# Four transformer layers on one core: collecting and normalising inside the experts' block, attention groups loaded during the projection

### Which function is being tuned?

```python
x = x + _L0_xattn_ref(_layernorm(x), ctx, ctx, mask, ...)  # 16 heads of 16, masked scores set to 1e-11
x = x + _L0_ffn_ref(_layernorm(x), ...)    # a small attention, then top 2 of 8 experts, 256 -> 512 -> 256
x = x + _L1_xattn_ref(_layernorm(x), ...)  # 16 heads of 64, causal
x = x + _L1_ffn_ref(_layernorm(x), ...)    # top 2 of 8 experts with capacity 256, 256 -> 1024 -> 256, + bias
x = x + _L2_xattn_ref(_layernorm(x), ...)  # similarity attention with the context
x = x + _L2_ffn_ref(_layernorm(x), ...)    # top 2 of 16 gated experts of 128, and a shared one
x = x + _L3_xattn_ref(_layernorm(x), ...)  # 16 heads of 16, no mask
x = x + _L3_ffn_ref(_layernorm(x), ...)    # mixtures of 12 matrices, top 3
```

### Which lines change?

`combine` and the normalisation after it become a class, `Collect`, whose parts run at the end of the experts' block: SyncE and ScalarE each read one of the two results per token as soon as all are stored, ScalarE scales the first by its weight, GpSimd adds it to `x`, VectorE adds the second and normalises, by groups of four tiles, and TensorE and ScalarE transpose a group while the next is summed. The bias of L1's experts is added to `x` between VectorE's copies in the experts' loop. TensorE reads a tile's expert once, behind the up-projection of the tile before. In the attentions with heads of 16, v's stores move from GpSimd's queue to SyncE's, and the loads of the first four groups are issued from SyncE within the projection, one half of a group per job from the seventh job on; in L0 the selector rows are loaded within `masks16`. L3's attention has no `layernorm` of its own any more, and a block `load` issues its weights. The normalised rows, their transpose and the context stay in tensors of the whole kernel, and the context is read once in place of three times.

```diff
+AHEAD = 4
+
+
+def take_half(queue, n, half, taken, scratch):
+
+    qs, ks, vs, s_q, s_v = taken
+    qp, kp, vp = scratch
+    b, g, i = n // NG, n % NG, n % AHEAD
+    buf, src, order = ((qs, qp, Q_PARTS), (ks, kp, K_PARTS))[half]
+    for r, part in enumerate(order):
+        queue.dma_start(buf[r * HD:(r + 1) * HD, i, :, :],
+                        src[part, g * GH * HD:(g + 1) * GH * HD, b * S:(b + 1) * S].rearrange("(h d) n -> d h n", h=GH)
+                        ).then_inc(s_q[i], 16)
+
+
+def take_v(queue, n, taken, scratch):
+
+    qs, ks, vs, s_q, s_v = taken
+    b, g, i = n // NG, n % NG, n % AHEAD
+    queue.dma_start(vs[:, i, :, :], scratch[2][b * S:(b + 1) * S, g * P:(g + 1) * P].rearrange("(t p) n -> p t n", p=P)
+                    ).then_inc(s_v[i], 16)
+
...
         @block.sync
         def _(sp):
             for j, (k, hb, b) in enumerate(JOBS):
+                sp.wait_ge(s_vt, j + 1)
+                sp.dma_start(vp[j * P:(j + 1) * P, :], vt[:, j % R, :, :].rearrange("p h d -> p (h d)")
+                             ).then_inc(s_vo[j % R], 16)
                 sp.wait_ge(s_low, j + 1)
                 dst = (qp, kp)[k][:, hb * P:(hb + 1) * P, b * S:(b + 1) * S].rearrange("a p n -> p a n")
                 sp.dma_start(dst, parts[:, j % R, :, :]).then_inc(s_out[j % R], 16)
+                if j == R + 2:
+
+                    for i in range(R):
+                        sp.wait_ge(s_out[i], 16)
+                        sp.wait_ge(s_vo[i], 16)
+                if R + 2 <= j < R + 2 + 2 * AHEAD:
+                    n, half = (j - R - 2) // 2, (j - R - 2) % 2
+                    take_half(sp, n, half, taken, scratch)
+                    if half:
+                        take_v(sp, n, taken, scratch)
             for i in range(R):
                 sp.wait_ge(s_out[i], 16 * (len(JOBS) // R))
                 sp.wait_ge(s_vo[i], 16 * (NT // R))
...
         @block.gpsimd
         def _(pool):
             for j in range(len(JOBS)):
-                pool.wait_ge(s_vt, j + 1)
-                pool.dma_start(vp[j * P:(j + 1) * P, :], vt[:, j % R, :, :].rearrange("p h d -> p (h d)")
-                               ).then_inc(s_vo[j % R], 16)
                 pool.wait_ge(s_mid, j + 1)
                 nc.gpsimd.tensor_tensor(parts[:, j % R, 2, :], rest[:, j % R, :], parts[:, j % R, 1, :],
...
+            sp.wait_ge(s_cast, 1)
+            sp.dma_start(sel_head, selb[:, :, :]).then_inc(s_selected, 16)
+            sp.wait_ge(s_selected, 16)
+            for i in range(AHEAD):
+                sp.dma_start(ks[KR:KR + MR, i, :, :], sel_head).then_inc(s_hd, 16)
...
         @block.sync
         def _(sp):
-            sp.wait_ge(selected, 16)
-            for i in range(R):
-                sp.dma_start(ks[KR:KR + MR, i, :, :], sel_head).then_inc(s_hd, 16)
-            for n in range(N):
-                b, g = n // NG, n % NG
-                if n >= R:
-                    sp.wait_ge(s_sk, 16 * (n - R + 1))
-                for buf, src, order in ((qs, qp, Q_PARTS), (ks, kp, K_PARTS)):
-                    for i, a in enumerate(order):
-                        sp.dma_start(buf[i * HD:(i + 1) * HD, n % R, :, :],
-                                     src[a, g * GH * HD:(g + 1) * GH * HD, b * S:(b + 1) * S]
-                                     .rearrange("(h d) n -> d h n", h=GH)).then_inc(s_q[n % R], 16)
-                if n >= R:
-                    sp.wait_ge(s_pv, 2 * (n - R + 1))
-                sp.dma_start(vs[:, n % R, :, :], vp[b * S:(b + 1) * S, g * P:(g + 1) * P]
-                             .rearrange("(t p) n -> p t n", p=P)).then_inc(s_v[n % R], 16)
+            for n in range(R, N):
+                sp.wait_ge(s_sk, 16 * (n - R + 1))
+                take_half(sp, n, 0, taken, scratch)
+                take_half(sp, n, 1, taken, scratch)
+                sp.wait_ge(s_pv, 2 * (n - R + 1))
+                take_v(sp, n, taken, scratch)
...
+        def all_put(queue):
+            for i in range(RY):
+                queue.wait_ge(s_st[i], 16 * ((N - i + RY - 1) // RY))
...
+            all_put(sp)
+            collect.load(sp, 0)
...
@@ -1293,11 +1325,15 @@
                 if written is not None and j + R < N:
                     gather(j + R)
                 put(j)
-            for i in range(RY):
-                pool.wait_ge(s_st[i], 16 * ((N - i + RY - 1) // RY))
+            collect.first(nc, pool)
 
         @block.tensor
         def _(pe):
+            expert = {}
+
+            def look_up(j):
+                expert[j] = pe.value_load(expert_of[0:1, j:j + 1], min_val=0, max_val=E - 1)
...
@@ -1310,9 +1346,9 @@
                 pe.wait_ge(s_xt, j + 1)
                 if j >= 2:
                     pe.wait_ge(s_h, j - 1)
-                e = pe.value_load(expert_of[0:1, j:j + 1], min_val=0, max_val=E - 1)
+                e = expert[j]
...
                 pe.wait_ge(s_ht, j + 1)
                 if j >= 2:
                     pe.wait_ge(s_y, j - 1)
-                e = pe.value_load(expert_of[0:1, j:j + 1], min_val=0, max_val=E - 1)
+                e = expert.pop(j)
...
+            look_up(0)
...
                 if UP <= s < N + UP:
                     go_up(s - UP)
+                    if s - UP + 1 < N:
+                        look_up(s - UP + 1)
                 if HIDDEN <= s < N + HIDDEN:
                     turn_hidden(s - HIDDEN)
                 if s >= DOWN:
                     go_down(s - DOWN)
+            pe.wait_ge(s_h, N)
+            collect.tensor(nc, pe)
...
+            all_put(act)
+            collect.load(act, 1)
+            collect.scalar(nc, act)
...
+            collect.vector(nc, dve)
...
+class Collect:
...
+    def load(self, queue, k):
+        for g in range(B):
+            queue.dma_start(self.y[k][:, g * QT:(g + 1) * QT, :], rows(self.ys[k * T + g * S:k * T + (g + 1) * S, :])
+                            ).then_inc(self.s_y[k][g], 16)
+
+    def first(self, nc, pool):
+        for t in range(NT):
+            pool.wait_ge(self.s_scaled, t + 1)
+            nc.gpsimd.tensor_tensor(self.x[:, t, :], self.x[:, t, :], self.y[0][:, t, :], ALU.add).then_inc(self.s_first, 1)
+
+    def vector(self, nc, dve):
+        own = InOrder(dve, self.s_own)
+
+        def normalize(g):
+            r = slice(g * QT, (g + 1) * QT)
+            dve.wait_ge(self.s_std, g + 1)
+            own.after(nc.vector.reciprocal(self.rstd[:, r], self.std[:, r]))
+            for t in range(g * QT, (g + 1) * QT):
+                nc.vector.tensor_scalar(self.xn[:, t, :], self.x[:, t, :], self.mv[:, t, 0:1], self.rstd[:, t:t + 1],
+                                        ALU.subtract, ALU.mult).then_inc(self.s_norm, 1)
+
+        for g in range(B):
+            dve.wait_ge(self.s_y[1][g], 16)
+            for t in range(g * QT, (g + 1) * QT):
+                dve.wait_ge(self.s_first, t + 1)
+                nc.vector.scalar_tensor_tensor(self.x[:, t, :], self.y[1][:, t, :], self.wk[:, t, 1:2], self.x[:, t, :],
+                                               ALU.mult, ALU.add).then_inc(self.s_x, 1)
+            for t in range(g * QT, (g + 1) * QT):
+                dve.wait_ge(self.s_x, t + 1)
+                last = nc.vector.bn_stats(self.stats[:, t, :], self.x[:, t, :])
+            own.after(last)
+            for t in range(g * QT, (g + 1) * QT):
+                last = nc.vector.bn_aggr(self.mv[:, t, :], self.stats[:, t, :])
+            own.after(last)
+            r = slice(g * QT, (g + 1) * QT)
+            nc.vector.tensor_scalar(self.ve[:, r], self.mv[:, r, 1], EPS, None, ALU.add).then_inc(self.s_var, 1)
+            if g >= 1:
+                normalize(g - 1)
+        normalize(B - 1)
+
+    def tensor(self, nc, pe):
+        for n in range(B * DC):
+            g, c = n // DC, n % DC
+            if c == 0:
+                pe.wait_ge(self.s_norm, QT * (g + 1))
+            if n >= 2:
+                pe.wait_ge(self.s_ev, n - 1)
+            for i in range(QT):
+                last = nc.tensor.transpose(self.banks[n % 2][:, i * P:(i + 1) * P],
+                                           self.xn[:, g * QT + i, c * P:(c + 1) * P], self.ident[:, :])
+            last.then_inc(self.s_tr, 1)
+
+    def scalar(self, nc, act):
+        def turned(g):
+            for n in range(g * DC, (g + 1) * DC):
+                act.wait_ge(self.s_tr, n + 1)
+                nc.scalar.activation(self.xnT[:, n % DC, g * S:(g + 1) * S], self.banks[n % 2][:, :], ACT.Identity
+                                     ).then_inc(self.s_ev, 1)
+
+        def scaled(g):
+            act.wait_ge(self.s_y[0][g], 16)
+            for t in range(g * QT, (g + 1) * QT):
+                nc.scalar.activation(self.y[0][:, t, :], self.y[0][:, t, :], ACT.Identity, scale=self.wk[:, t, 0:1]
+                                     ).then_inc(self.s_scaled, 1)
+
+        scaled(0)
+        for g in range(B):
+            if g + 1 < B:
+                scaled(g + 1)
```

(115 more changed lines are left out.)

105 lines of the change are left out of this document (38 added, 67 removed).

### What does the profiler show before the change?

One profiled execution on the slowest core, in us unless ns is written; L12 is line 12 of the kernel. 1 busy time (PEld: TensorE's weight loads), 2 busy tenths in 40 slices (PEclk: granted clock), 3 DMA queues, 4 the chain that ended last, 5 costly groups with the idle time before them and its releaser, 6 DMA issues. The chain is left out here.

```text
span 3072.7 us, 35948 instructions
## 1 busy us (share of the span) xinstructions
PE 2483.3 (81%) x11453; PEld 1568.0 (51%) x11480; DVE 1533.6 (50%) x4483; ACT 926.3 (30%) x2136; POOL 526.4 (17%) x652
## 2 busy tenths in 40 slices
PE   6899963579439999999669948686984799689999
PEld 3334441446325566565546635373652233368888
DVE  5277755532455555556321043425445687465455
ACT  3256631122135544545211102101112477300100
POOL 3022200034102222222022210004242311000000
PEclk9899986689759999999779978787997899889899
DMA  6532100412220000000213320002514522000001
GB/s 227 171 85 69 45 6 5 168 54 64 76 105 1 1 1 1 1 1 1 83 41 117 118 82 1 16 28 72 127 58 158 160 80 69 18 13 18 18 18 35
DMA packets 157855, 185.19 MB, mean 60 GB/s; under 512 B 19156, under 2 KB 133984, under 8 KB 157020
## 3 DMA queue, kind: packets, MB, share of 16 engines
q1 hardware_dynamic: 136728, 136.37, 14.2%
q0 software_dynamic: 14176, 40.08, 4.1%
q10 hardware_dynamic: 6768, 6.45, 0.6%
HBM read 137.70 MB, written 45.14 MB: 60 GB/s over the span
## 5 line engine op out<-in xcount | busy, mean ns | idle before, releaser
L1991 POOL TENSOR_SCALAR L1a_prob<-L1a_prob,L1a_rec 128x128 f32<-128x128 f32 (+3 forms) x128 | 143.2, 1119 | 528.2 <-DVE L1a_rec L1915 519.2
L543 DVE CUSTOM_DVE_ANT_0 L0at_junk<-L0at_sq,L_neg_q 128x512 bf16<-128x512 f32 x256 | 167.8, 688 | 80.6 <-PE L0at_sq L440 80.5
L1895 DVE CUSTOM_DVE_ANT_0 L1a_prob<-L1a_sq,L1x_am 128x128 f32<-128x128 f32 (+3 forms) x256 | 112.7, 486 | 152.6 <-PE L1a_sq L1775 152.6
L539 DVE TENSOR_REDUCE L3at_rowmax<-L3at_sq 128x1 f32<-128x512 f32 x256 | 161.3, 683 | 53.2 <-PE L3at_sq L440 52.4
L2397 PE MATMUL L3fm_pp<-L3f_w,L3f_xnT 128*128 128x256 f32 x768 | 168.9, 381 | 0.0
L2397 PE MATMUL L3fm_pp<-L3f_w,L3fm_hT 128*128 128x256 f32 x768 | 168.8, 384 | 0.0
L2005 ACT ACTIVATE L1a_prob<-L1a_prob,L1a_neg 128x128 f32<-128x128 f32 (+3 forms) x256 | 140.1, 550 | 89.0 <-DVE L1a_en L1905 89.0
L590 ACT ACTIVATE L0at_prob<-L0at_sk 128x512 f32<-128x512 f32 x256 | 139.2, 599 | 65.7 <-PE L0at_sk L467 55.8
L2397 PEld LDWEIGHTS L3fm_pp<-L3f_w,L3fm_hT 128*128 128x128 f32 x768 | 147.9, 193 | 21.1 <-issue 0.6
L2397 PEld LDWEIGHTS L3fm_pp<-L3f_w,L3f_xnT 128*128 128x128 f32 x768 | 145.8, 191 | 19.4
L590 ACT ACTIVATE L3at_prob<-L3at_sk 128x512 f32<-128x512 f32 x256 | 134.6, 603 | 45.7 <-PE L3at_sk L464 45.1
(11 more groups left out here) (549 smaller groups left out, 4929.1 us busy)
## 6 DMA issues: line engine op xcount, KB each, us to landing
L1f_wa<-in_L_w SPq DMA_DIRECT2D x8, 1024.0 KB, 9.2
L1f_wd<-in_L_w SPq DMA_DIRECT2D x8, 1024.0 KB, 6.0
L0at_qs<-q_parts SPq DMA_DIRECT2D x96, 64.0 KB, 2.4
L0at_ks<-k_parts SPq DMA_DIRECT2D x96, 64.0 KB, 2.4
L3at_qs<-q_parts SPq DMA_DIRECT2D x96, 64.0 KB, 2.3
L3at_ks<-k_parts SPq DMA_DIRECT2D x96, 64.0 KB, 2.3
L3f_w<-in_L_W SPq DMA_DIRECT2D x24, 256.0 KB, 2.7
v_padded<-L0pj_vt POOLq DMA_DIRECT2D x16, 256.0 KB, 3.4
```

The costliest lines, as they stand in the source:

```text
L539: ins = nc.vector.tensor_reduce(dst, sq[k % NS][:, :], AX.X, ALU.max)
L543: ins = nc.vector.tensor_tensor_reduce(junk[:, k % 2, :], sq[k % NS][:, :], masks["neg_q"][:, (n // NG) * QT + t, :], 1.0, 3.0 * BIG, ALU. ...
L1895: nc.vector.tensor_tensor_reduce(prob[:, n % 2, h, tri_at(t)], sq[h][:, AT[t]:AT[t] + (t + 1) * P], am[:, n // NP, tri_at(t)], 1.0, 3.0 * BIG,
L1991: ins = nc.gpsimd.tensor_scalar(u, u, rec[:, 1, t:t + 1], None, ALU.mult)
```

### What were the times without the change?

| what | us |
|---|---|
| median of three runs | 3075.6 |
| the profiled execution's own time | 3074.45 |
| its span | 3072.7 |
| TensorE (PE) busy | 2483.3, 81% |
| VectorE (DVE) busy | 1533.6, 50% |
| ScalarE (ACT) busy | 926.3, 30% |
| GpSimd (POOL) busy | 526.4, 17% |
| DMA, mean over the span | 60 GB/s |

### What happened to the run time?

The changed kernel takes 3041.22 us (median of four runs, 3037.31 to 3049.2), against 3073.47 us for the kernel before beside it: a ratio of 0.99, 95% interval 0.9874 to 0.9925. The profiled execution has a span of 3035.5 us, 37.2 us less than before; it is the fastest of the four runs, so the 37.2 us stand above the 32.3 us between the medians.

The account below looks back on a forecast made before the run. The kernel was taken as a row of blocks with barriers, so TensorE's waits at block joints are whole-kernel time. Joints 29, attentions 11 and look-ups 12 sum to 52 us: 3075.6 - 52 = 3024 us, range 2998 to 3045.

Parts of the forecast that it names:

- the joints: Three joints, experts to next normalisation: 9 to 10 us each before L1 and L3, 15 before L2, 5 back; 29 us saved.
- the look-ups: Gaps before the up-projections of L2's experts close when read one tile ahead: 10 us, and 2 more in L0's.
- the attentions: Waits of 10.8 and 16.5 us for the first groups at two attentions nearly vanish, projections lengthen: 11 us net saved.
- 8 us per projection: SyncE falls behind with loads and moved stores in the projection's window, lengthening each projection by an estimated 8 us.
- L0 to L1: Joint before L1: 9 to 10 us saved.
- L1 to L2: Joint before L2: 15 us saved, as the bias add also leaves the joint.
- L2 to L3: Joint before L3: 9 to 10 us saved, with 5 us given back for the projection's weights.
- the earlier read: Before L3, reads no longer wait for the block's end: 5 us saved of VectorE's 15.45 us idle.
- Spreading the sum over ScalarE, GpSimd and VectorE: Before L3, halves VectorE's 14.75 us of adds, but groups chain through three engines: about 4 us is left.
- L3's weights: Before L3, the projection's weights, once loaded behind the normalisation, now follow it: 5 us back.

### Why the prediction held in time and failed in its sum

The forecast was 3024 us with a range of 2998 to 3045; the kernel took 3041.2, a gain of 32 us or about 1% where 52 us were forecast, and 17 us slower than said. Of its three terms only that of the joints was near; those of the look-ups and of the attentions missed by some 20 and 27 us, in opposite directions, and partly cancelled. That the time came out inside the range owes much to this luck.

**The main cause of the gain is the removed look-up of the expert's number on TensorE.** With the two look-ups per tile put back, and all the rest of the change kept, the kernel took 3070.5 us instead of 3041.2 (3073.7 before). L2's experts, 48 tiles, take 85.7 us with one look-up read ahead, 89.9 with one in place, 116.3 with two and 142.4 with three: each one beyond the first adds 26 us, 0.54 to 0.55 us per tile. With one read ahead, TensorE is busy for 62.0 us in 62 of that stage, so the first is almost wholly covered by the array's work; no run here has none. A look-up is three instructions on TensorE's queue, in the changed kernel (ns min/median/max):

```profile
L1335 PEldq FUSED_REGOPS  x88: 151/151/165, 635.2 to 2263.5; - x88
L1335 PEldq SEQ_ASSERT  x88: 18/18/28, 635.5 to 2263.7; - x88
L1335 PEldq TENSOR_LOAD <-L2f_expert_of x48: 296/301/312, 2187.1 to 2263.2; - x48
```

The load itself takes 0.30 us here (at most 0.57 in the kernel before, this one and the three with other look-ups); register operations and a range check follow it. The 0.54 us are the price of the three with what stands between them. The Trainium skill, page "DMA: Bandwidth & Descriptors", section "Latency and other measured facts", gives a `tensor_load` a floor of about 600 ns; by that 48 of them would take an estimated 29 us. That this is near the measured 26 us is chance, as the trace shows the load at half that floor; the measurement decides.

**Step that failed: "the look-ups leave 10.4 us of gaps", hence 12 us.** The term was of the right sign and mis-sized: it measured 31.8 us in L2 and 1.2 us in L0. I read the gap from the wait of TensorE's matmuls (10.4 us), whose ends the profile models, so that part of the idle time is booked as work. The rows of the weight loads in the same profile had the full price: 25.2 and 15.5 us idle before the two projections, of which 7.9 us together were left after the change. L0's tiles, with 18 matmuls and transposes each by the trace in place of L2's 9, kept the array busy throughout (a stretch of 120 us is 100% busy before and after), so the same change gave next to nothing there: that stage took 169.5 us before and 168.3 after, and in the changed kernel with two look-ups, with one directly ahead of its tile, and with three it took 170.6, 170.7 and 170.6 us.

**Step that failed: the loads ahead of the attentions, "11 us net" gained.** The mechanism was named, SyncE's queue falling behind, but I took it at 8 us per projection, and it was 15 to 16. In L3 the queue handles two jobs, the projection's unit of work, in 8.7 to 9.2 us, where TensorE needs 5.16: six loads of q 3.1 to 3.6 us, six of k 3.1 to 3.2, v 0.43, four stores 1.8. Over four pairs that is a lag of 14 to 16 us, in two projections. Part of the miss is the price of a load: 0.55 us in this window (26.3 us for 48) against the 0.45 us of the row that I read, 4.8 us more. What it buys are waits of 10.8 and 16.5 us, so the stretches from the projection to the attention became 5.0 and 11.1 us longer, not shorter; 3.0 of the 11.1 us come from the late weights (below). With the loads put back at the attention's start the kernel took 3024.0 us; with the k halves issued from ScalarE's queue, the same bytes, 3016.4 us. So it was issue time on one queue that bound the projections of the changed kernel, not bandwidth: the DMA engines' share was 0.81 there, and rose to 1.04 with two queues. Either way of mending it gave back 16 to 20 us in the two stretches; loading early was worth nothing more than loading at the attention's start. The Trainium skill, page "DMA: Bandwidth & Descriptors", section "Anatomy of one DMA — SWDGE (gpsimd) path", puts the sequencer's dispatch on GpSimd's path at about 50 ns. That is another path; for SyncE's queue the trace here shows 0.45 us per load (2.69 us for six), and this case goes by that.

**The joints: 29 us forecast, 22.7 measured.** A joint, from the experts' last stored result to the next layer, adds the results and normalises them; these prices are read from the timelines, as no run changes them alone. L0 to L1 gave 8.2 us, L1 to L2 12.8 (the bias add also left the joint), L2 to L3 1.7. In the last, the earlier read was worth 5.9 us (5 forecast). Spreading the sum over ScalarE, GpSimd and VectorE gave 2.0 us (4 forecast): VectorE paces the joint still, with 23.6 us of work in place of 26.4, as its sums fell from 14.75 to 8.9 us but statistics and normalisation by groups grew by some 3 us. GpSimd's addition of 0.78 us a tile in place of VectorE's 0.46 holds back the first group alone. L3's weights, no longer loaded behind the normalisation, cost 6.7 us (5 forecast): 7.2 us pass from the joint's end to the projection, 0.5 before. They cost 3.0 us more within the projection, which the prediction left out: TensorE had stood idle for 7.8 us, and the first 8.2 us ran at a granted clock of 0.64 (a matmul of 512 columns took up to 1.22 us there, at 1.2 GHz, and 0.59 at 2.4); the same work took 5.2 us at 1.00 before.

**Not foreseen: L2's stretch from the similarity to its experts grew by 10.1 us.** No code of it changed but where its normalised input and the context lie. 2.0 us are a barrier ahead of the experts (TensorE waits 3.0 us there, 1.0 before), at which the kernel frees its used semaphores, and 1.5 us a longer wait for the experts' weights (6.4 against 4.9 us). The other 6.6 us are spread over its stages, 2.8 of them where TensorE's granted clock was lower: 32 transposes took 6.6 us around 0.68 (5.1 around 0.83 before), and the router's 64 matmuls 13.8 us at 0.50 (12.6 at 0.56). Why the clock was lower there stays open. In the six profiles of the changed kernel and its variants the stretch took 348.3 to 353.7 us, in the one profile before 343.0: it varies, but was longer in all six.

### What carries over to other kernels?

Price what TensorE's queue does between matmuls (register reads, waits) from the idle time of the weight loads, not from the matmuls' wait row, and compare a tile's queue time with the array's: below it a read was free here (L0's tiles), above it each cost its full 0.54 us (L2's). Before loads are moved into a busy stage, add up the issue time of every transfer on that queue per step against the step's length, and compare with issuing them later: here that was as good as a second queue, and simpler. A joint that leaves one engine for three gains only what comes off the engine that paces it; grouping its other work can take part of that back. Weights that come late to a stage can cost more than their wait: the first matmuls behind it ran at the lower clock.

### What did the runs show of the hardware that I had not expected?

A register read on TensorE that nothing uses cost as much as one that a matmul needs: 26.1 us for 48, beside 26.4, though the load itself takes 0.30 us. And issues held their queue up to three times as long where the DMA engines were full: with a second queue issuing the k loads, the engines' share rose from 0.81 to 1.04 (248 to 315 GB/s), and a v store that had held SyncE's queue for 0.50 us held it for up to 1.45 us, though the other queue had stopped issuing by then.
